# A compressed interaction network on one core: the first layer of the first chunk without rounded passes, stores on another queue, and the head of the first half moved in front of the last layer

## The chip, the cores and the metric

One core of a Trainium2 chip runs the whole program. The metric is the device time of one execution in microseconds (us); lower is better.

## The reference, cut to what matters

```python
e = stack of 39 table rows per sample          # (B=1024, F=39, D=16)
h = e
for i, (W, b) in enumerate(zip(Ws, bs)):       # three layers
    z = einsum('bfd,bgd->bfgd', e, h)          # all products of field pairs
    cur = relu(einsum('bfgd,fgl->bld', z, W.reshape(F, Fk, 128)) + b)
    if i != 2: h, direct = cur[:, :64], cur[:, 64:]
    else:      direct = cur
z = concat(directs).sum(-1)                    # (1024, 256), summed over D
h = concat([z, dense_ctx])                     # 256 + 16 columns
h = relu(h @ W_top1 + b_top1)                  # 512
h = relu(h @ W_top2 + b_top2)                  # 256
y = h @ W_top3                                 # (1024, 1)
```

## The kernel before, in words

The 1024 x 16 columns (sample, dimension) are cut into 32 chunks of 512 columns (32 samples). For each chunk, the embedding rows are gathered by GpSimd (POOL, `emb`), stored to a DRAM buffer (`x_rows`, by `store_rows`), and loaded again in three arrangements: `x_self`, `x_shift` (layer 0; 39 x 3 rows of 7 tiles) and `x_quad` (layers 1 and 2; ten tiles). Chunk c+2 is loaded while chunk c is computed.

A layer is a list of jobs, each of one or two tiles of 128 x 512. VectorE (DVE) makes the product z of a job; TensorE (PE) multiplies it with the weights and accumulates all tiles of the layer in one PSUM bank (`contract`). The string `JOBS` gives the order and the kind of each job: in "2S2", the job starts at tile 2, is of kind S and has two tiles. Kind N (`z_nat`) is a plain fp32 matmul, which the trace shows as two instructions a tile. Kinds S and Q are split: ScalarE (ACT) rounds z to `z_hi` (`split_hi`), DVE (S) or POOL (Q) subtracts to get `z_lo` (`split_lo`), and PE makes three single passes a tile: `z_hi` with `w_hi`, `z_hi` with `w_lo`, `z_lo` with `w_hi`. Below, a job is named by its string, for instance 2Q.

The order on PE is: layer 0 of chunk 0 (`first_jobs`), then for every chunk c layer 1 of c, layer 0 of c+1, layer 2 of c. ACT turns the bank of layers 0 and 1 into the next h: two activations `h_straight` (lines 487 and 488) and four `h_turned` (495).

POOL issues the gathers and makes the `z_lo` of the Q jobs, in one stream: before the first `z_lo` of chunk 0 it waits in `gather_rows` until chunk 1's stores have landed (`x_stored`), since their buffer is filled again by the gather of chunk 3.

SyncE (SP) issues the stores and loads in program order; ACT issues half of chunk 0's stores. The buffers of a kind form a ring, and the position in it is counted over the whole program.

The head ("top", line 731 `top`) runs in two halves of 512 samples. A half has seven outputs, n = 0 to 6: four of the first matrix (`hid1`), two of the second (`hid2`) and y. Its matmuls take `sum01` and `sum2`, the sums over D, and the 16 rows of `dense`. Weights come into `x_shift`, the dense rows into `x_quad[0]`; in the trace a matmul `...<-x_quad,x_shift` of 16 rows is the dense term, one of 128 rows belongs to the second matrix. After layer 1 of chunk 31, PE makes the four `hid1` outputs of the first half, then layer 2 of chunk 31, then the rest of the first half and the whole second half.

## Time and profile before

| | |
|---|---|
| three runs, us | 1237.27, 1240.84, 1242.11 (median 1240.84) |
| profiled execution, us | 1239.92 |
| its span in the trace, us | 1238.1 |
| PE busy, us (share) | 1195.5 (97%) |
| DVE busy | 1128.1 (91%) |
| POOL busy | 997.7 (81%) |
| ACT busy | 837.7 (68%) |

The span reaches from the first to the last instruction of the profile. Busy times are sums over an engine's instructions; an engine's idle time counts only where another one waits for it. The granted clock is the share of full speed that TensorE got: 1.0 is 2.4 GHz, 0.5 is 1.2 GHz.

### The profile page before, as it was taken

How to read it: one execution, taken by the hardware profiler on the slowest of the kernel's cores; microseconds unless marked ns; L12 is line 12 of the kernel's file. 1: busy time of each engine (PE TensorE's matmuls, PEld its weight loads, DVE VectorE, ACT ScalarE, POOL GpSimd, SP SyncE). 2: the span in 40 equal slices, each digit the busy share in tenths (PEclk: the TensorE clock that was granted, in tenths of full speed). 3: DMA queues.
4: the chain of work that ended last, by engine and by line, in shares of the span. 5: the costliest groups of instructions: out<-in, count | busy, mean ns of one | idle time of the engine just before them, and what ended most of it. 6: DMA issues, size and time to landing. Idle time of an engine off the chain costs nothing.

```text
span 1238.1 us, 17267 instructions
## 1 busy us (share of the span) xinstructions
PE 1195.5 (97%) x4056; PEld 766.4 (62%) x4056; DVE 1128.1 (91%) x1044; ACT 837.7 (68%) x1022; POOL 997.7 (81%) x643
## 2 busy tenths in 40 slices
PE   0799999999999999999999999999999999999998
PEld 0466666666666666666666666666666666666542
DVE  3699999999999999999999999999999999999830
ACT  2477766677777666777776677777666777776632
POOL 6688888888888889888888988888888988855530
PEclk9899999999999999999999999999999999999989
DMA  6887556556655555665556556655565666543100
GB/s 182 175 185 175 119 124 141 123 133 153 146 122 122 134 130 121 146 150 138 120 120 146 121 126 154 149 129 120 127 136 124 137 153 141 123 115 77 38 0 1
DMA packets 114763, 157.09 MB, mean 127 GB/s; under 512 B 80907, under 2 KB 86667, under 8 KB 106262
## 3 DMA queue, kind: packets, MB, share of 16 engines
q1 hardware_dynamic: 103494, 153.88, 54.1%
q0 software_dynamic: 10240, 2.64, 2.2%
q14 instruction: 44, 0.36, 0.1%
q8 instruction: 9, 0.15, 0.0%
q10 hardware_dynamic: 976, 0.06, 0.0%
HBM read 152.63 MB, written 3.87 MB: 126 GB/s over the span
## 4 chain that ended last, share of the span: by engine, by line
PE 93%; DMA 2%; POOL 2%; issue 1%; SPq 1%; ACT 1%; DVE 0%; POOLq 0%; DVEq 0%
PE ps_layer L696 90%; POOL emb L393 2%; PE self_ps L731 1%; DMA x_shift<-x_rows 1%; PE ps_layer L731 1%; DMA emb<-table,rows_all 1%; PE h_straight L731 1%; PE h_turned L731 1%; SPq L307 0%; SPq L301 0%; SPq L267 0%; DVE z_pool L608 0%; POOL z_lo L416 0%; ACT h_turned L495 0%; ACT z_hi L477 0%
## 5 line engine op out<-in xcount | busy, mean ns | idle before, releaser
L416 POOL TENSOR_TENSOR z_lo<-z_pool,z_hi 128x1024 fp32r<-128x1024 f32 x288 | 684.7, 2394 | 121.7 <-ACT z_hi L477 110.3
L696 PE MATMUL ps_layer<-z_nat,w_all 128*128 128x512 f32 (+1 forms) x1088 | 508.8, 597 | 31.3 <-DVE z_nat L608 31.3
L696 PE MATMUL ps_layer<-z_hi,w_hi 128*128 128x512 f32 (+1 forms) x960 | 471.6, 491 | 0.0
L696 PE MATMUL ps_layer<-z_hi,w_lo 128*128 128x512 f32 (+1 forms) x960 | 380.8, 397 | 0.0
L477 ACT ACTIVATE z_hi<-z_pool 128x1024 fp32r<-128x1024 f32 x288 | 303.2, 1053 | 80.1 <-DVE z_pool L608 70.7
L696 PEld LDWEIGHTS ps_layer<-z_nat,w_all 128*128 128x128 f32 (+1 forms) x1088 | 207.5, 191 | 207.7 <-issue 183.9
L477 ACT ACTIVATE z_hi<-z_ps 128x1024 fp32r<-128x1024 f32 (+1 forms) x192 | 196.9, 1026 | 199.6 <-DVE z_ps L608 194.3
L393 POOL DMA_INDIRECT emb<-table,rows_now x290 | 276.7, 954 | 66.5 <-issue 59.7
L696 PE MATMUL ps_layer<-z_lo,w_hi 128*128 128x512 f32 (+1 forms) x960 | 303.2, 397 | 3.8 <-DVE z_lo L615 3.5
L615 DVE TENSOR_TENSOR z_lo<-z_ps,z_hi 128x1024 fp32r<-128x1024 f32 (+1 forms) x192 | 235.0, 1224 | 12.0 <-ACT z_hi L477 12.0
L696 PEld LDWEIGHTS ps_layer<-z_hi,w_hi 128*128 128x128 f32 (+1 forms) x960 | 181.6, 189 | 88.9 <-issue 53.4
L608 DVE TENSOR_TENSOR z_nat<-x_quad,h_straight 128x1024 f32<-128x1024 f32 x192 | 230.3, 1213 | 6.3 <-ACT h_straight L488 6.3
L696 PEld LDWEIGHTS ps_layer<-z_hi,w_lo 128*128 128x128 f32 (+1 forms) x960 | 181.6, 189 | 87.7 <-issue 53.7
L608 DVE TENSOR_TENSOR z_pool<-x_quad,h_turned 128x1024 f32<-128x1024 f32 x192 | 233.0, 1214 | 0.0
L696 PEld LDWEIGHTS ps_layer<-z_lo,w_hi 128*128 128x128 f32 (+1 forms) x960 | 180.3, 189 | 49.4 <-DVE z_lo L615 4.2
L495 ACT ACTIVATE h_turned<-ps_layer,bias 32x512 f32<-32x512 f32 x256 | 164.9, 644 | 4.1
L608 DVE TENSOR_TENSOR z_ps<-x_quad,h_turned 128x1024 f32<-128x1024 f32 x128 | 156.5, 1222 | 0.0
L608 DVE TENSOR_TENSOR z_pool<-x_quad,h_straight 128x1024 f32<-128x1024 f32 x96 | 116.8, 1217 | 25.6 <-ACT h_straight L488 25.6
L608 DVE TENSOR_TENSOR z_nat<-x_shift,self_ps 117x1024 f32<-117x1024 f32 (+1 forms) x96 | 99.3, 1035 | 9.1 <-issue 4.7
L487 ACT ACTIVATE h_straight<-ps_layer,bias 64x512 f32<-64x512 f32 x64 | 41.5, 648 | 51.3 <-PE ps_layer L696 50.5
L638 DVE TENSOR_REDUCE sum<-r 128x512 f32 (+1 forms) x66 | 44.8, 679 | 7.7 <-ACT r L511 7.7
L488 ACT ACTIVATE h_straight<-ps_layer,bias 64x512 f32<-64x512 f32 x64 | 41.7, 652 | 0.8
(46 smaller groups left out, 287.0 us busy)
## 6 DMA issues: line engine op xcount, KB each, us to landing
x_quad<-x_rows SPq DMA_DIRECT2D x256, 256.0 KB, 4.5
x_shift<-x_rows SPq DMA_DIRECT2D x192, 156.0 KB
x_shift<-x_rows SPq DMA_DIRECT2D x96, 234.0 KB
x_quad<-x_rows SPq DMA_DIRECT2D x128, 128.0 KB
x_self<-x_rows SPq DMA_DIRECT2D x96, 78.0 KB
emb<-table,rows_now POOLq DMA_INDIRECT x290
x_rows<-emb SPq DMA_DIRECT2D x158, 20.0 KB
w_all<-w SPq DMA_DIRECT2D x2, 1280.0 KB, 9.2
```

The lines of the kernel that those rows point to most:

```text
L393: nc.gpsimd.indirect_dma_start(out=emb[slot][:, m * D:(m + 1) * D], out_offset=None, in_=table, in_offset=bass.IndirectOffsetOnAxis(ap=row ...
L416: nc.gpsimd.tensor_tensor(part(z_lo, job, c, q), z_of(job, c, q), part(z_hi, job, c, q).bitcast(F32), ALU.subtract).then_inc(lo_made[PSPLI ...
L477: nc.scalar.activation(part(z_hi, job, c, q), z_of(job, c, q), ACT.Copy).then_inc(hi_made[kind], 1)
L487: nc.scalar.activation(h[0][0:H, :], ps[layer][0:H, :], ACT.Relu, bias=bias[layer][0:H, :])
L488: nc.scalar.activation(h[0][H:P, :], ps[layer][0:H, :], ACT.Relu, bias=bias[layer][0:H, :]).then_inc(h_made[layer], 1)
L495: relu = nc.scalar.activation(h[1][k * R:(k + 1) * R, :], ps[layer][g, :], ACT.Relu, bias=bias[layer][g, :])
L608: nc.vector.tensor_tensor(z_of(job, c, q), x, h.rearrange("p (o n) -> p o n", o=1).broadcast_to([job.parts, job.n, CH]), ALU.mult).then_in ...
L615: nc.vector.tensor_tensor(part(z_lo, job, c, q), z_of(job, c, q), part(z_hi, job, c, q).bitcast(F32), ALU.subtract).then_inc(lo_made[DSPLI ...
L638: nc.vector.tensor_reduce(total[:, bass.ds(c * BC, BC)], r[:].rearrange("p (b d) -> p b d", d=D), mybir.AxisListType.X, ALU.add).then_inc( ...
L696: return nc.tensor.matmul(ps[bank][:], w[0:rows, at + t, :], v[0:rows, t, :], start=first and j is jobs[0] and t == 0, stop=last and j is ...
L731: mm = nc.tensor.matmul(top_bank(n)[0:w.shape[-1], :], w, v, start=first and k == 0, stop=last and k == len(terms) - 1)
```

## The change

Four things are changed.

1. Layer 0 of chunk 0 uses the string `FIRST`, in which job 2 is of kind N instead of S. All four jobs are plain fp32. In all chunks, `x_shift` arrives in four parts instead of three (tiles 0-1, 2-3, 4-5, 6), each with its semaphore.
2. Chunk 1's six stores are issued by ACT instead of SP, behind the six activations of h. SP issues all three parts of chunk 0's `x_quad` straight behind `x_shift`.
3. On PE, the second matrix and y of the first half stand in front of layer 2 of chunk 31, behind the four `hid1` outputs. ACT's activations for them are woven between its other work.
4. The dense rows and the last 16 rows of `w_top1` are loaded four times, at partitions 0, 32, 64 and 96, and the dense term of output m reads copy m. In the second half the four dense terms come first, then the four of `sum01`, then those of `sum2`.

```diff
+FIRST = "0N2 2N2 4N2 6N1"
-SHIFT_ENDS = (2, 4, T0)
+SHIFT_ENDS = (2, 4, 6, T0)
...
-        hid2 = z_pool
+        dense = [x_quad[0][g * R:g * R + DENSE, 8:10, :].rearrange("p t n -> p (t n)") for g in range(QUADS)]
+        wt1_dense = [wt1[g * R:g * R + DENSE, 2, :] for g in range(QUADS)]
+        hid2 = [x_quad[0][:, 4:4 + M2 // P, :], z_pool[0]]
...
-            load_quad(0, 0, 0)
-            emb_there(0, 1)
-            store_x(1, 1)
-            for g in quad_parts[1:]:
+            for g in quad_parts:
                 load_quad(0, 0, g)
...
-            for j in first_jobs:
-                if j.split:
-                    split_hi(j, None, 0)
             relu_h(0, first_jobs[-1], None)
             relu_h_turned(0)
+            act.wait_ge(emb_in[1], 16 * GATHERS)
+            store_rows(nc.scalar, 1, 1, 0, F, range(FL))
+            store_rows(nc.scalar, 1, 1, F, XROWS, range(WRAPS))
             for j in early:
                 split_hi(j, 0, 0)
...
-            pe.wait_ge(w_split_made, sum(j.split for j in first_jobs))
             contract(first_jobs, None, 0, 0, 1)
...
+            def from_dense(half_b, m, g):
+
+                return [(wt1_dense[g][:, m * P:(m + 1) * P], dense[g][:, half_b * CH:(half_b + 1) * CH])]
...
-                        pe.wait_ge(top_in, 8 * 16)
+                        pe.wait_ge(top_in, 14 * 16)
...
                         for m in range(M1 // P):
-                            top(m, maps01(0, m) + maps2(0, m))
+                            top(m, from_dense(0, m, m) + maps01(0, m) + maps2(0, m))
+                        hidden2(0)
+                        y(0)
                     contract(jobs2, c, q, 2, c + 1)
...
-            hidden2_y(0)
+            for m in range(M1 // P):
+                top(TOP + m, from_dense(1, m, m), last=False)
             pe.wait_ge(r01_used, CHUNKS + 2)
             for m in range(M1 // P):
-                top(TOP + m, maps01(1, m), last=False)
+                top(TOP + m, maps01(1, m), first=False, last=False)
```

The first place is ACT's stream at the start, from the last activations of chunk 0's first h to its first roundings (`emb` to `x_rows` are the stores). Before:

```order
L488 ACTIVATE h_straight<-ps_layer,bias 64x512
L495 ACTIVATE h_turned<-ps_layer,bias 32x512 x4
L477 ACTIVATE z_hi_0<-z_pool 128x1024
L477 ACTIVATE z_hi_1<-z_ps 128x1024
L477 ACTIVATE z_hi_1<-z_pool 128x1024
```

and of the change:

```order
L488 ACTIVATE h_straight<-ps_layer,bias 64x512
L495 ACTIVATE h_turned<-ps_layer,bias 32x512 x4
L269 DMA x_rows<-emb 32x10x16 x3
L269 DMA x_rows<-emb 32x9x16
L269 DMA x_rows<-emb 32x10x16 x2
L477 ACTIVATE z_hi_0<-z_pool 128x1024
L477 ACTIVATE z_hi_0<-z_ps 128x1024
```

The six stores now stand between h and the rounding of 2Q, the first `z_hi` that PE needs in layer 1.

The second place is PE's stream behind the fourth `hid1` output of the first half. Before:

```order
L731 MATMUL ps_layer<-sum,x_shift 128x512 x2
L696 MATMUL ps_layer<-z_hi_3,w_hi 128x512
L696 MATMUL ps_layer<-z_hi_3,w_lo 128x512
L696 MATMUL ps_layer<-z_hi_3,w_hi 128x512
L696 MATMUL ps_layer<-z_hi_3,w_lo 128x512
L696 MATMUL ps_layer<-z_lo_3,w_hi 128x512 x2
```

and of the change:

```order
L750 MATMUL ps_layer<-sum,x_shift 128x512 x2
L750 MATMUL self_ps<-x_quad,x_shift 128x512 x4
L750 MATMUL ps_layer<-x_quad,x_shift 128x512 x4
L750 MATMUL self_ps<-x_quad,x_self 1x512 x2
L714 MATMUL ps_layer<-z_hi_3,w_hi 128x512
L714 MATMUL ps_layer<-z_hi_3,w_lo 128x512
```

The ten matmuls of the second matrix and y come in front of layer 2.

The third place is PE's stream at the start of the second half, directly behind layer 2 or, before, behind y of the first half. Before:

```order
L731 MATMUL h_straight<-x_quad,x_shift 128x512
L731 MATMUL h_straight<-sum,x_shift 128x512
L731 MATMUL h_turned<-x_quad,x_shift 128x512
L731 MATMUL h_turned<-sum,x_shift 128x512
L731 MATMUL self_ps<-x_quad,x_shift 128x512
L731 MATMUL self_ps<-sum,x_shift 128x512
L731 MATMUL ps_layer<-x_quad,x_shift 128x512
L731 MATMUL ps_layer<-sum,x_shift 128x512
```

and of the change:

```order
L750 MATMUL self_ps<-x_quad,x_shift 128x512
L750 MATMUL ps_layer<-x_quad,x_shift 128x512
L750 MATMUL h_straight<-x_quad,x_shift 128x512
L750 MATMUL h_turned<-x_quad,x_shift 128x512
L750 MATMUL self_ps<-sum,x_shift 128x512
L750 MATMUL ps_layer<-sum,x_shift 128x512
L750 MATMUL h_straight<-sum,x_shift 128x512
L750 MATMUL h_turned<-sum,x_shift 128x512
```

Terms of 16 rows and of 128 rows no longer alternate.

## Rows read from the trace of the kernel before

**Rows 1.** The page's first part: busy us (share) and instructions of each engine

```profile
PE 1195.5 (97%) x4056; PEld 766.4 (62%) x4056; DVE 1128.1 (91%) x1044; ACT 837.7 (68%) x1022; POOL 997.7 (81%) x643
```

**Rows 2.** Stretches, PE alone: length, PE busy (instructions), granted clock, DMA share, GB/s

```profile
48.45:1169.10 1120.65, 1120.35 (x3896) 1.00 0.59 133
1169.11:1188.14 19.03, 16.17 (x24) 0.74 0.00 0
1188.14:1203.73 15.59, 15.59 (x56) 0.99 0.00 0
1203.73:1213.34 9.61, 8.83 (x21) 1.00 0.00 0
1213.34:1221.25 7.91, 7.91 (x17) 1.00 0.00 0
```

**Rows 3.** Timeline of the start: start, duration, engine, line, count, idle before

```profile
28.44 3.75 PE L696 MATMUL ps_layer<-z_nat,w_all 117*128 117x512 f32 x4 [28.44 <-DVE z_nat L608]
...
35.17 1.22 DVE L608 TENSOR_TENSOR z_nat<-x_shift,self_ps 117x1024 f32<-117x1024 f32 x1 [4.26 <-DMA x_shift<-x_rows]
...
37.44 0.68 DVE L608 TENSOR_TENSOR z_nat<-x_shift,self_ps 117x512 f32<-117x512 f32 x1
...
42.89 0.65 ACT L487 ACTIVATE h_straight<-ps_layer,bias 64x512 f32<-64x512 f32 x1 [10.92 <-PE ps_layer L696]
...
45.73 3.78 PE L696 MATMUL ps_layer<-z_nat,w_all 128*128 128x512 f32 x4 [2.88 <-DVE z_nat L608]
...
46.84 1.06 ACT L477 ACTIVATE z_hi<-z_pool 128x1024 fp32r<-128x1024 f32 x1
...
48.08 2.37 POOL L416 TENSOR_TENSOR z_lo<-z_pool,z_hi 128x1024 fp32r<-128x1024 f32 x1 [4.53 <-ACT z_hi L477]
...
51.02 1.02 PE L696 MATMUL ps_layer<-z_lo,w_hi 128*128 128x512 f32 x2
```

**Rows 4.** The chain that ended last, pieces of the start: start, us, what

```profile
29.13 9.52 DMA emb<-table,rows_all
...
50.19 12.73 DMA x_shift<-x_rows
```

**Rows 5.** Timeline: SP's stores of chunk 1 and POOL's wait for them

```profile
38.73 2.87 SPq L267 DMA_DIRECT2D x_rows<-emb  x6
...
43.35 0.19 POOL L388 COPY rows_now<-rows_all 128x10 int32 x1 [0.79 <-DMA x_rows<-emb]
```

**Rows 6.** Line 476, stretch 43 to 46 us: duration, first and last start

```profile
L476 ACTq EVENT_SEMAPHORE  x1: 17/17/17, 43.6 to 43.6; - x1
```

**Rows 7.** Stretches, all engines: clock, DMA share and GB/s at the end

```profile
32.00:36.00 4.00, 2.09 (x5) 1.17 (x4) 0.83 (x1) 0.00 (x0) 3.08 (x4) 1.00 0.99 188
...
48.00:52.00 4.00, 4.00 (x9) 2.45 (x8) 4.00 (x4) 2.08 (x2) 3.75 (x3) 0.52 0.91 204
```

**Rows 8.** Timeline of the end: SP, PE and ACT around the first half's head

```profile
1147.61 0.83 SPq L313 DMA_DIRECT2D x_shift<-w_top  x2
...
1169.11 1.12 PE L731 MATMUL self_ps<-x_quad,x_shift 16*128 16x512 f32 x2
...
1172.08 1.12 PE L731 MATMUL ps_layer<-x_quad,x_shift 16*128 16x512 f32 x2
...
1172.90 2.61 ACT L495 ACTIVATE h_turned<-ps_layer,bias 32x512 f32<-32x512 f32 x4
...
1177.97 1.81 PE L731 MATMUL self_ps<-x_quad,x_shift 16*128 16x512 f32 x2 [2.86 <-ACT x_quad L516]
...
1203.73 3.59 PE L731 MATMUL self_ps<-x_quad,x_shift 128*128 128x512 f32 x8
...
1211.54 1.88 PE L731 MATMUL self_ps<-z_pool,x_self 128*1 128x512 f32 x4 [0.78 <-ACT z_pool L516]
```

**Rows 9.** Timeline: PE in the `sum2` terms of the second half

```profile
1221.68 1.02 PE L731 MATMUL h_straight<-sum,x_shift 128*128 128x512 f32 x2
...
1222.54 1.02 PE L731 MATMUL h_turned<-sum,x_shift 128*128 128x512 f32 x2
```

More of the change, by code:

```diff
@@ L56, with layer_jobs @@
         2: "0Q2 2N2 4N2 6Q2 8N2 10S2 12Q2 14Q2 16S2 18Q2"}
-SHIFT_ENDS = (2, 4, T0)
+FIRST = "0N2 2N2 4N2 6N1"
+SHIFT_ENDS = (2, 4, 6, T0)
 QUAD_ENDS = (4, 6, TX)
-def layer_jobs(layer):
-    jobs = [Job(layer, int(g[:-2]), int(g[-1]), KINDS.index(g[-2])) for g in JOBS[layer].split()]
+def layer_jobs(layer, jobs=None):
+    jobs = [Job(layer, int(g[:-2]), int(g[-1]), KINDS.index(g[-2])) for g in (jobs or JOBS[layer]).split()]
     tiles = sorted(t for j in jobs for t in range(j.t0, j.t0 + j.n))
@@ L72, in plan @@
 def plan():
-    first, chunk = layer_jobs(0), layer_jobs(1) + layer_jobs(0) + layer_jobs(2)
+    first, chunk = layer_jobs(0, FIRST), layer_jobs(1) + layer_jobs(0) + layer_jobs(2)
     per = []
@@ L313, in load_top @@
                     sp.dma_start(wt1[:, k, :], w_top1[k * P:(k + 1) * P, :]).then_inc(top_in, 16)
-                sp.dma_start(wt1[0:DENSE, 2, :], w_top1[2 * P:, :]).then_inc(top_in, 16)
+                for g in range(QUADS):
+                    sp.dma_start(wt1_dense[g], w_top1[2 * P:, :]).then_inc(top_in, 16)
+                    sp.dma_start(dense[g], dense_t).then_inc(top_in, 16)
                 sp.dma_start(wt2, w_top2.rearrange("(k p) n -> p k n", p=P)).then_inc(top_in, 16)
@@ L318, in load_top @@
                 sp.dma_start(bt2, b_top2).then_inc(top_in, 16)
-                sp.dma_start(dense, dense_t).then_inc(top_in, 16)
             shift_parts, quad_parts = range(len(SHIFT_ENDS)), range(len(QUAD_ENDS))
@@ L516, in relu_top, with hidden1, hidden2, copy_y @@
                 nc.scalar.activation(to, top_bank(n)[:], ACT.Relu, bias=bias_m[:, m:m + 1]).then_inc(ps_m_read, 1)
+            def hidden1(half_b, m):
+                relu_top(half_b * TOP + m, hid1[half_b][:, m, :], bt1, m)
+            def hidden2(half_b, m):
+                relu_top(half_b * TOP + M1 // P + m, hid2[half_b][:, m, :], bt2, m)
+            def copy_y(half_b):
+                n = half_b * TOP + TOP - 1
+                act.wait_ge(ps_m_made, n + 1)
+                nc.scalar.activation(y_sb[:, half_b * CH:(half_b + 1) * CH], top_bank(n)[0:1, :],
+                                     ACT.Copy).then_inc(ps_m_read, 1)
             splits1, splits0, splits2 = [[j for j in jobs if j.split] for jobs in (jobs1, jobs0, jobs2)]
@@ L546, in body @@
                     split_hi(splits2[0], c, q)
+                    if end:
+                        act.wait_ge(top_in, 14 * 16)
+                        hidden1(0, 0)
                     relu_h_turned(1)
+                    if end:
+                        hidden1(0, 1)
                     split_hi(splits2[1], c, q)
@@ L550, in body @@
                     if end:
-                        act.wait_ge(top_in, 8 * 16)
-                        for m in range(M1 // P):
-                            relu_top(m, hid1[0][:, m, :], bt1, m)
+                        hidden1(0, 2)
                     split_hi(splits2[2], c, q)
+                    if end:
+                        hidden1(0, 3)
                     split_hi(splits2[3], c, q)
@@ L558, in body @@
                         relu_h(0, jobs0[-1], c)
-                    for j in splits2[4:]:
-                        split_hi(j, c, q)
+                    split_hi(splits2[4], c, q)
+                    if end:
+                        hidden2(0, 0)
+                    split_hi(splits2[5], c, q)
+                    if end:
+                        hidden2(0, 1)
+                        copy_y(0)
+                    split_hi(splits2[6], c, q)
                     if not end:
@@ L571, in _ @@
             blocks(act, body)
-            for half_b in range(2):
-                n = half_b * TOP
-                if half_b:
-                    for m in range(M1 // P):
-                        relu_top(n + m, hid1[1][:, m, :], bt1, m)
-                for m in range(M2 // P):
-                    relu_top(n + M1 // P + m, hid2[half_b][:, m, :], bt2, m)
-                act.wait_ge(ps_m_made, n + TOP)
-                nc.scalar.activation(y_sb[:, half_b * CH:(half_b + 1) * CH], top_bank(n + TOP - 1)[0:1, :],
-                                     ACT.Copy).then_inc(ps_m_read, 1)
+            for m in range(M1 // P):
+                hidden1(1, m)
+            for m in range(M2 // P):
+                hidden2(1, m)
+            copy_y(1)
         @block.vector
@@ L724, in top @@
             def top(n, terms, first=True, last=True):
-                if first and n < TOP and n >= 2:
+                if first and 2 <= n < TOP:
                     pe.wait_ge(ps_m_read, n - 1)
-                elif first and n >= TOP + 2:
-                    pe.wait_ge(ps_m_read, max(TOP, n - 3))
+                elif first and n == TOP:
+                    pe.wait_ge(ps_m_read, TOP)
+                elif first and n >= TOP + 4:
+                    pe.wait_ge(ps_m_read, n - 3)
                 for k, (w, v) in enumerate(terms):
```

15 lines of the change are left out of this document (8 added, 7 removed).

## The prediction

> **What bounds the kernel now.** I read the page's busy times first: PE is busy 97% of the span [rows 1]. Then the windows of PE show where the rest lies. From 48.45 to 1169.10 us PE idles 0.30 us in all [rows 2]: in the 32 chunks nothing but PE's own work sets the time, and a part of the change that leaves PE's start and end alone is worth nothing there. So only two places count: when PE begins its unbroken run, and what happens after 1169.1.
>
> The timeline of the start shows PE at the lower clock level and waiting. Two plain tiles take 3.75 us at 28.44, where the same four instructions of full speed take half of the 3.59 of eight [rows 3, 8]. Layer 0 ends with the activation at 42.89. PE starts layer 1 at 45.73 after 2.88 us of waiting, and reaches the `z_lo` of 2Q at 51.02; the granted clock is 0.52 in 48 to 52 us [rows 3, 7]. In the chain that ended last, the start hangs on two transfers: chunk 1's gather, 9.52 us behind its issue, and chunk 1's `x_shift`, 12.73 us behind its issue, at 62.92 [rows 4].
>
> At the end, the first half's head costs 19.03 us, of which PE is busy 16.17 at a mean clock of 0.74. The third output waits 2.86 us for ACT's reading of the first, since ACT has the four `h_turned` at 1172.90 and more in front of it, and PE comes back at the lower level [rows 2, 8].
>
> **The end, step by step.** Layer 2 now starts at 1188.14 and takes 15.59; the second matrix and y of the first half then cost 9.61, the first eight matmuls of the second half 7.91, the rest stays [rows 2].
>
> The four `hid1` outputs: one takes 2.97 us, from its dense term's start to that of the next (1169.11 to 1172.08) [rows 8]. ACT, whose readings take about 0.7 (0.65 for 64 rows in [rows 3]), now reads output 0 in front of `h_turned`, at about 1172.9, so output 2 doesn't wait, and `h_turned` ends 0.7 later (1176.2). Output 1 is read till 1176.9, in time for output 3 at 1178.0. PE ends them at 1169.11 + 4 x 2.97 = 1181.0. PE then waits for ACT's reading of the last one, as it does at 1211.54 for 0.78 us [rows 8]; I take 0.9, till 1181.9. No 2.86 us gap is left, so I take the full clock. The second matrix up to y's start takes 1211.54 - 1203.73 = 7.81, with the 0.78 wait for ACT in it, and y 1.80: 9.61 as now. Layer 2 begins at 1181.9 + 9.6 = 1191.5, 3.4 later than now, and ends at 1207.1. The second half begins there instead of at 1213.34: **6.3 us gained**.
>
> Behind the moved block on ACT stand the roundings for layer 2. They have cover: PE needs the last, 18Q, some 14 us after layer 2 begins, and ACT, then POOL (2.37) need under 4 us for it. If that cover were gone each us would cost one. DVE gets its `h_turned` 0.7 later, hidden by the same block. SP begins the loads of the head's data at 1147.61 at 0.4 each [rows 8]; six more make that 2.5 longer, and PE wants them at 1169.
>
> The second half's dense terms: alternating, eight matmuls take 7.91 [rows 2], about 1.0 each. The four `sum01` terms in a row take 0.86 each as in [rows 9], 3.4. No row shows four 16-row terms at four places of the array in a row. Bounds: 1.0, if they run side by side, and 4.2, if each costs what it does now. Plain back-to-back pace would be 3.4. I take the middle, 2.6, plus 0.2 for the change of form: 6.2 instead of 7.9, **1.7 gained** (0.1 to 3.3). The following wait for `sum2` has cover: ACT's and DVE's 0.7 each against over 4 us.
>
> The Trainium skill ("TensorE: Matmul & The Clock Gate", Packing small matmuls) says that matmuls of up to 32 rows in distinct row groups run at the same time, 3.07 times as fast for four. By it the four would take about 1.4 and the gain be 2.9; no row here shows it.
>
> **The start.** The last part of `x_shift` lands at 35.17 for three tiles [rows 3]. Tiles 4-5 come sooner, tile 6 at about the same 35.2, as the same bytes precede it; with 0.68 of product it is ready at 35.9. PE works from 28.44 without the gap for `z_hi` and `z_lo`: four tiles at the lower level until about 35.3. Then three tiles take 2.6 or 5.1 by the clock: layer 0 ends at 38 to 40.4 instead of 42.89. I take 38, since PE has been busy for 7 us by then.
>
> The six activations take 3.95 (42.89 to 46.84). Line 476's semaphore instruction, behind them in the program, ran at 43.6, inside them [rows 6]: ACT's queue runs ahead of its engine. So the six stores are issued at about 38.7 to 41.6, if the gather is there (about 38.7, as now), as SP's 2.87 us at 38.73 [rows 5]. If they hold ACT instead, they go out 3 us later.
>
> What is queued behind them: the rounding of 2Q, PE's first need. Without delay it is at 42.6 instead of 46.84. But POOL makes 2Q's `z_lo` only behind `gather_rows`, which waits for the stores' landing: now 1.75 us behind the last issue (43.35), and SP's bytes were through. Now all of chunk 0's `x_quad` (2.6 MB) with `x_shift` and `x_self` (1.9 MB) is in the queues from 22 us on; at 188 GB/s [rows 7] they last until about 46.5. The stores land at 43.4 at best, at 48.2 if they must wait for that. The copy, a wait and 2.37 of `z_lo` follow, 2.9 together: PE gets 2Q's `z_lo` between 46.3 and 51.1, instead of 51.02. I take the middle, 48.7: 2.3 gained. But PE again idles for 3 us there, its second restart. Now one restart (45.73) lasts at the lower level till about 51.9, that is 6.2 us; at 1178 it lasted 10.2. At the lower level a us gives half: 3.1 lost, against 0.4 lost now behind 51.02. Sum 2.3 - 2.7: **about nothing**, between +5 (no delay, no second restart) and -2.7 (landing at 48.2).
>
> The Trainium skill ("DMA: Bandwidth & Descriptors", Queues, rings and completion order) says that a DMA engine goes round the queue rows that have work, a packet from each, so ACT's stores would not wait for all of SP's loads. By it the landing would be nearer 45 than 48.2; no row here has stores on one queue against loads on the other.
>
> SP's loads for chunk 1 start behind the same landing, 48.2 at worst instead of 45.7. They have 1.9 MB to move and then land near 60.6, before the 62.92 of now, because chunk 0's loads are through. Three more loads a chunk on SP (0.4 each) lie beside a chunk's 35 us (1120.65 / 32) [rows 2].
>
> **Sum.** 6.3 + 1.7 + 0 = 8.0. The profiled execution took 1239.92 (span 1238.1), 0.9 below the median of 1240.84. 1239.9 - 8.0 = 1231.9; against the median **1232.8**.
>
> **The rivals.**
> 1. The start gains. The stores land by about 44, PE has no second wait and stays at speed: 3 to 5 more, 1228 to 1230. For it: nothing but the load on the queues delays them. Chance 0.22.
> 2. The start loses. The stores wait for `x_quad`, or hold ACT, or the lower level lasts as at 1178: 2 to 4.6 less, 1235 to 1237.5. For it: the gather landed 9.52 us late under the same load [rows 4]. Against: six small stores. Chance 0.20.
> 3. The clock falls in the 0.9 us gaps of the head, and the second matrix runs slowly as at 1178: up to 5 lost, about 1238, no change. Against: the 0.78 gap at 1211 kept 1.00 [rows 2, 8]. Chance 0.05.
> 4. Slower than before. ACT waits for chunk 1's gather behind all of `x_quad`. Each us of that landing past 42 delays 2Q's stores and `z_lo` by one; landing at 48.3 costs 8 with the clock and gives 1240. From 49 it is slower, from 55 by over 0.5% (about 1247). For it: the gather already was the slowest landing; against: its pieces came before `x_quad`'s bytes. Chance 0.04.
> 5. The four dense terms run side by side. It lies inside each case: 1.5 less, 1231.3 for the forecast. Chance 0.5 beside any case.
>
> **How the numbers follow.** The forecast's case holds 0.49, with 1230 to 1235. The range takes in most of rivals 1 and 2: 1226.5 to 1238. A change under 0.5% (6.2 us) can't be told from none in a measurement of this kernel, so faster is under 1234.6: 0.47 of the forecast's case, 0.22 of rival 1 and 0.07 of rival 2, 0.76. Slower is most of rival 4: 0.03. The rest is 0.21.
>
> **What would show it.** After: layer 0's last `h_straight` of chunk 0 near 38; POOL's copy between 43.4 and 48.2; PE's idle time before 2Q's `z_lo`; layer 2 of chunk 31 starting some 22.4 us behind the end of its layer 1, with clock 1.00; the eight first matmuls of the second half in 4.7 to 7.8. It would be wrong if the clock fell in the moved block, or if PE had a stall in layer 1 of chunk 0 beyond 3 us.

## The result, and the profile after

The changed kernel takes 1231.06 us (median of four runs, 1230.41 to 1231.99); the kernel before took 1239.52 beside it. The ratio is 0.9932, 95% interval 0.9908 to 0.9955. The profiled execution took 1230.62, its span is 1228.7, 9.4 less than before.

The page's first part, as [rows 1]:

```profile
PE 1185.5 (96%) x4054; PEld 763.0 (62%) x4054; DVE 1127.5 (92%) x1043; ACT 836.5 (68%) x1021; POOL 998.4 (81%) x643
```

The same stretches as [rows 2], for all engines (length, then busy time of PE, PEld, DVE, ACT, POOL; the granted clock, DMA share and GB/s at the end):

```profile
48.45:1170.07 1121.62, 1118.73 (x3891) 733.77 (x3891) 1092.36 (x1000) 801.32 (x966) 956.01 (x602) 1.00 0.60 133
1170.07:1192.42 22.35, 20.79 (x45) 7.08 (x44) 14.44 (x13) 14.21 (x19) 9.40 (x4) 1.00 0.00 0
1192.42:1207.66 15.24, 15.24 (x55) 10.12 (x54) 0.00 (x0) 1.65 (x2) 2.34 (x1) 1.00 0.00 0
1207.66:1212.27 4.61, 4.61 (x17) 1.94 (x17) 0.69 (x1) 0.69 (x1) 0.00 (x0) 1.00 0.00 0
1212.27:1228.70 16.43, 12.61 (x29) 4.54 (x27) 0.00 (x0) 4.71 (x7) 0.00 (x0) 1.00 0.01 1
```

The head of the first half starts at 1170.07 instead of 1169.11, so in these two traces the start has lost 0.96 us. From there to the second half it is 37.59 instead of 44.23 (1169.11 to 1213.34), at a clock of 1.00 throughout. The first eight matmuls of the second half, up to the first `sum2` term, take 4.61 instead of 8.34 (1213.34 to 1221.68 [rows 2, 9]). The last stretch is the same: 16.43 against 1238.1 - 1221.68 = 16.42. The sum is -0.96 + 6.64 + 3.73 = 9.41: that is the whole difference of the spans.

The timeline of the start, where [rows 3, 5] stood:

```profile
28.66 9.08 PE L714 MATMUL ps_layer<-z_nat,w_all 117*128 117x512 f32 x14 [28.66 <-DVE z_nat L626]
...
37.78 0.65 ACT L487 ACTIVATE h_straight<-ps_layer,bias 64x512 f32<-64x512 f32 x1 [12.91 <-PE ps_layer L714]
...
38.60 0.93 ACTq L269 DMA_DIRECT2D x_rows<-emb  x2
39.12 0.64 ACT L495 ACTIVATE h_turned<-ps_layer,bias 32x512 f32<-32x512 f32 x1
...
41.30 1.19 ACTq L269 DMA_DIRECT2D x_rows<-emb  x1
...
42.59 1.06 ACT L477 ACTIVATE z_hi<-z_pool 128x1024 fp32r<-128x1024 f32 x1 [0.86 <-DVE z_pool L626]
...
48.38 0.19 POOL L388 COPY rows_now<-rows_all 128x10 int32 x1 [5.72 <-DMA x_rows<-emb]
48.93 2.36 POOL L416 TENSOR_TENSOR z_lo<-z_pool,z_hi 128x1024 fp32r<-128x1024 f32 x1 [0.35 <-POOL rows_now L388]
...
51.34 1.22 PE L714 MATMUL ps_layer<-z_lo,w_hi 128*128 128x512 f32 x2 [5.70 <-POOL z_lo L416]
```

Layer 0 runs unbroken and its first activation comes 5.1 us earlier (42.89 before). ACT issues the stores between its activations, and its rounding of 2Q is 4.25 earlier (46.84 before). But POOL, which has had that `z_hi` since 43.65, stands at its copy until the stores land, 5.0 later than before, and PE gets 2Q's `z_lo` 0.32 later. The 5 us are all there, in PE's idle time at 51.34. The chain that ended last names the transfer, which takes 6.83 us from its last issue on (start, us, what):

```profile
41.30 6.83 DMA x_rows<-emb
48.93 2.37 POOL z_lo L416
51.34 1118.80 PE ps_layer L714 x3890
```

PE's windows there (length, busy, clock, DMA share, GB/s) show the lower level behind the wait: PE idles from 45.6, the clock falls in 47 to 48 and comes back only in 54 to 55:

```profile
47.00:48.00 1.00, 0.00 (x0) 0.83 0.00 0
48.00:49.00 1.00, 0.00 (x0) 0.50 0.00 0
...
54.00:55.00 1.00, 1.00 (x4) 0.76 0.84 230
```

The timeline of the end:

```profile
1170.07 1.12 PE L750 MATMUL self_ps<-x_quad,x_shift 16*128 16x512 f32 x2
...
1173.74 0.67 ACT L516 ACTIVATE x_quad<-self_ps,x_self 128x512 f32<-128x512 f32 x1
1174.44 2.62 ACT L495 ACTIVATE h_turned<-ps_layer,bias 32x512 f32<-32x512 f32 x4
...
1176.00 1.12 PE L750 MATMUL self_ps<-x_quad,x_shift 16*128 16x512 f32 x2
...
1182.78 3.70 PE L750 MATMUL self_ps<-x_quad,x_shift 128*128 128x512 f32 x8 [0.78 <-ACT x_quad L516]
...
1207.66 0.69 PE L750 MATMUL self_ps<-x_quad,x_shift 16*128 16x512 f32 x1
1207.67 0.69 PE L750 MATMUL ps_layer<-x_quad,x_shift 16*128 16x512 f32 x1
1207.68 0.69 PE L750 MATMUL h_straight<-x_quad,x_shift 16*128 16x512 f32 x1
1207.68 0.69 PE L750 MATMUL h_turned<-x_quad,x_shift 16*128 16x512 f32 x1
...
1208.74 1.12 PE L750 MATMUL self_ps<-sum,x_shift 128*128 128x512 f32 x2
```

ACT reads output 0 at 1173.74, in front of `h_turned`; output 2 starts at 1176.00 without the 2.86 us wait of [rows 8]. In the second half the four dense terms start within 0.02 us of each other, and the next term 1.08 us behind the first.

### The profile page after: what moved, and what is told of

Read it like the earlier page. It is cut to its first block, busy times and chain, and to the rows that moved or that the text cites. A ratio compares the mean times of both kernels' runs of the same rounds, so it can differ in the third digit from the quotient of the medians.

```text
span 1228.7 us, 17532 instructions
## 1 busy us (share of the span) xinstructions
PE 1185.5 (96%) x4054; PEld 763.0 (62%) x4054; DVE 1127.5 (92%) x1043; ACT 836.5 (68%) x1021; POOL 998.4 (81%) x643
## 4 chain that ended last, share of the span: by engine, by line
PE 96%; DMA 1%; POOL 1%; issue 1%; ACT 1%; SPq 0%; ACTq 0%; DVE 0%; POOLq 0%
PE ps_layer L714 93%; PE self_ps L750 1%; PE ps_layer L750 1%; POOL emb L393 1%; DMA x_rows<-emb 1%; PE h_straight L750 0%; POOL z_lo L416 0%; DMA emb<-table,rows_all 0%; DMA x_self<-x_rows 0%; ACT x_quad L516 0%; DMA bases_sb<-bases 0%; PE h_turned L750 0%; ACTq L269 0%; DVE z_nat L626 0%; ACT h_turned L495 0%
```

## The experiments

The kernel before was run beside each kernel on the same chip, and the ratio compares the two; its median is in the third column. Kernels with the same number there ran in one batch. Medians of different batches, the change's among them, compare less well: the kernel before itself goes from 1238.40 to 1241.38. Nothing of the computation is left out in any.

| run | median, us | the kernel before beside it | ratio (95%) | span |
|---|---|---|---|---|
| the change | 1231.06 | 1239.52 | 0.9932 (0.9908 to 0.9955) | 1228.7 |
| e_pool_first | 1226.84 | 1239.92 | 0.9901 (0.9878 to 0.9923) | 1225.0 |
| e_stores_sp | 1228.38 | 1239.92 | 0.9910 (0.9888 to 0.9931) | 1227.5 |
| e_first_split | 1230.74 | 1239.92 | 0.9925 (0.9902 to 0.9948) | 1229.4 |
| e_start_before | 1229.41 | 1239.92 | 0.9917 (0.9895 to 0.9938) | 1229.0 |
| e_dense_one_place | 1234.66 | 1241.38 | 0.9947 (0.9928 to 0.9966) | 1233.5 |
| e_layer2_first | 1230.73 | 1241.38 | 0.9919 (0.9897 to 0.9942) | 1229.3 |
| e_h_turned_first | 1236.87 | 1241.38 | 0.9972 (0.9955 to 0.9989) | 1235.2 |
| e_quad_late | 1230.62 | 1240.58 | 0.9918 (0.9895 to 0.9941) | 1229.2 |
| e_pool_split2 | 1227.53 | 1240.58 | 0.9894 (0.9876 to 0.9911) | 1224.7 |
| e_pool_before | 1241.93 | 1240.58 | 1.0003 (0.9986 to 1.002) | 1242.1 |
| e_weave_only | 1231.91 | 1240.58 | 0.9926 (0.9904 to 0.9948) | 1231.7 |
| e_pool_two | 1244.26 | 1238.40 | 1.0038 (1.0021 to 1.0054) | 1241.8 |

**The start: who holds PE at 51.34.** My theory was that the stores' late landing reaches PE through the order on POOL alone, and that it is late because of the loads that SP now puts in front. First POOL's order (e_pool_first):

```diff
-                    if more:
-                        gather_rows(c + 3, q + 3)
                     split_lo(lo1[0], c, q)
                     if more:
+                        gather_rows(c + 3, q + 3)
                         gather(q + 3, 0, 1)
```

> POOL makes the first z_lo of a chunk (2Q) in front of the gather of chunk c+3 instead of behind it, in every chunk; all else is the changed kernel. Theory A (the stores' late landing reaches PE only through POOL's order: copy at 48.38, z_lo at 48.93, PE waits 5.7 us): POOL's first z_lo starts at about 43.7, right behind ACT's z_hi (42.59 + 1.06), and PE has it at about 46.2; PE's gap before it is under 1 us, the clock stays at 1.00, and the time falls by 4 to 5 us, to about 1226 to 1227. Rival B (something else of the same age holds PE there, x_quad's late parts or the next layer 0's x_shift, which now also starts later because the gather of chunk 3 does): the 5.7 us gap shrinks but a new one of about the same sum comes within the first 20 us behind it, time 1230 to 1231. Rival C (the gather of chunk c+3 comes too late in the later chunks): over 1232.

The timeline:

```profile
43.84 2.38 POOL L416 TENSOR_TENSOR z_lo<-z_pool,z_hi 128x1024 fp32r<-128x1024 f32 x1 [0.88 <-ACT z_hi L476]
...
46.28 0.73 PE L713 MATMUL ps_layer<-z_lo,w_hi 128*128 128x512 f32 x2 [1.07 <-POOL z_lo L416]
...
48.00 0.19 POOL L388 COPY rows_now<-rows_all 128x10 int32 x1 [1.78 <-DMA x_rows<-emb]
```

The stores land as late as in the change (48.00), but 2Q's `z_lo` no longer waits for them: PE has `z_lo` 5.06 earlier, the head starts at 1166.38 instead of 1170.07, the median is 4.2 lower. Theory A holds, with a gap of 1.07 us at `z_lo` instead of under 1, and with two new waits of 1.39 and 0.67 us for the next two `z_lo`, which B had in kind but not in size. The cure and the change belong together, as the same edit in the kernel before shows (e_pool_before):

> The kernel before, with one edit: POOL makes the first z_lo of each chunk in front of the gather of chunk c+3. Theory A (the order on POOL matters only since the change: before it, POOL's copy ran at 43.35 and its z_lo then waited 4.53 us for ACT): no difference to the kernel before within 1 us, and the head of the first half starts at 1168 to 1170. Rival B (the order saves PE waits inside the 32 chunks too): over 2 us faster than before. The trace of before has 0.30 us of idle PE in the 32 chunks, which speaks against it.

No difference that the interval of the ratio shows, as expected: there ACT's `z_hi` was the last to come. The head starts at 1170.24, a little outside the expected 1168 to 1170.

Then the place of the stores (e_stores_sp): SP issues them again between the parts of `x_quad`, ACT has none.

```diff
-            for g in quad_parts:
+            load_quad(0, 0, 0)
+            emb_there(0, 1)
+            store_x(1, 1)
+            for g in quad_parts[1:]:
                 load_quad(0, 0, g)
...
-            act.wait_ge(emb_in[1], 16 * GATHERS)
-            store_rows(nc.scalar, 1, 1, 0, F, range(FL))
-            store_rows(nc.scalar, 1, 1, F, XROWS, range(WRAPS))
```

> Chunk 1's six stores go back to SP, between the first and the other two parts of chunk 0's x_quad, as before the change; the plain first layer, the four parts of x_shift and the new end stay. Theory A (ACT's queue behind all of x_quad makes the landing late): the stores land near 43.3 as before, POOL's copy is near 43.4, 2Q's z_lo reaches PE at about 46.3, PE's gap of 5.7 us goes below 1 us and the clock stays up; 4 to 5 us less than the changed kernel, about 1226 to 1227. Rival B (x_quad's later parts now come too late for the products of layer 1, since PE is 4 to 5 us earlier than in the kernel before): PE waits for DVE's z of the second and third job instead, and the gain is under 2 us, 1229 to 1231. Rival C (place of the stores is of no weight): 1231.

```profile
43.79 0.19 POOL L391 COPY rows_now<-rows_all 128x10 int32 x1 [0.77 <-DMA x_rows<-emb]
...
46.60 1.22 DVE L626 TENSOR_TENSOR z_nat<-x_quad,h_straight 128x1024 f32<-128x1024 f32 x1 [4.27 <-DMA x_quad<-x_rows]
```

The stores land in time, and the gap of PE is down to 0.93 us; but DVE now waits for `x_quad`'s second part, which A had left out. The gain is 2.7 us by the medians, between A and B. So one of the two transfers is late in either order. With POOL's order the late stores cost little; the late part of `x_quad` was not run with it.

Does the load in front of them delay the stores, or the queue? e_quad_late puts SP's wait for the gather between the parts of `x_quad`, with the stores on ACT:

```diff
-            for g in quad_parts:
+            load_quad(0, 0, 0)
+            emb_there(0, 1)
+            for g in quad_parts[1:]:
                 load_quad(0, 0, g)
```

> SP waits for chunk 1's gather between the first and the other two parts of chunk 0's x_quad, as before the change, but issues no stores; these stay on ACT's queue. Theory A (in the changed kernel the stores' packets began 3.2 us behind their issue because two more parts of x_quad were already in the DMA queues): parts 1 and 2 now come with or behind the stores, the stores land at 43.5 to 44.5 instead of about 46.7 to 48, POOL's copy runs before 45; but x_quad's later parts land near 49, so DVE waits for them as in the run with the stores on SP (4.3 us), and the time is 1228 to 1229.5. Rival B (it is ACT's queue itself that delivers late, or the six issues spread over the activations): POOL's copy still comes after 47, and the late x_quad is added: 1231 to 1233.

```profile
43.38 1.22 DVE L628 TENSOR_TENSOR z_nat<-x_quad,h_straight 128x1024 f32<-128x1024 f32 x1 [2.76 <-DMA x_quad<-x_rows]
...
47.54 0.19 POOL L390 COPY rows_now<-rows_all 128x10 int32 x1 [5.33 <-DMA x_rows<-emb]
```

The copy is hardly earlier, after 47 as B had it, PE waits 6.36 us for `z_lo`, and the time lies between A's and B's. The packet records of the three traces show where the time goes (1888 packets of 64 bytes each; us):

```
run          queue  first issue  first packet  last packet
e_stores_sp  SP     38.95        40.01         43.12
the change   ACT    38.60        41.76         46.66
e_quad_late  ACT    37.70        39.26         46.29
```

With less load in front the packets begin 1.6 instead of 3.2 us behind their issue: that part of A is right. But beside the parts of `x_quad` that SP issues at the same time the same packets take 7.0 us, where they take 3.1 on SP's queue with the loads behind them. The spread of ACT's issues is not the reason: the last one of e_quad_late ends at 40.7, the last packet 5.6 us later. In the change and in the seven runs that share its order of SP and ACT here, the first packet comes between 41.1 and 41.9, whether the issues begin at 38.2 or at 40.6, and the last one ends 0.9 to 1.0 us behind the last packet of `x_quad` (46.66 against 45.79 in the change). So there the stores are through only when the loads are. The load at their side fits all of this, but it is not shown as the cause. B, "the queue itself", is not excluded: from the last packet to POOL's copy it is 1.2 to 2.2 us on ACT's queue in the traces where POOL waits for the stores, 0.7 on SP's. No run had the stores on ACT's queue without loads.

Is the plain first layer worth anything? e_first_split makes job 2 of it 2S again; e_pool_split2 does so with POOL's new order.

```diff
-FIRST = "0N2 2N2 4N2 6N1"
+FIRST = "0N2 2S2 4N2 6N1"
...
+            for j in first_jobs:
+                if j.split:
+                    split_hi(j, None, 0)
             relu_h(0, first_jobs[-1], None)
...
+            pe.wait_ge(w_split_made, sum(j.split for j in first_jobs))
             contract(first_jobs, None, 0, 0, 1)
```

> Job 2 of chunk 0's layer 0 is split again (2S2: z_hi by ACT, z_lo by DVE), all else is the changed kernel: four parts of x_shift, stores on ACT's queue. Theory A (the 5 us that the plain layer takes off layer 0 are lost again, because the landing of the stores at 46 to 48 us decides when PE gets its first z_lo): the activation of h comes near 42 instead of 37.8, POOL's copy stays near 48.4 and PE's z_lo near 51.3 to 52; time equal to the changed kernel within 1.5 us. Rival B (the earlier layer 0 is worth its 4 to 5 us): 1235 to 1236.

> POOL's first z_lo stands in front of the gather, as in the run where that was the only edit (1226.84 us), and job 2 of chunk 0's layer 0 is split again. Theory A (the plain first layer is worth its time only where POOL no longer waits for the stores; with the wait, the two kernels with and without it measured 1231.06 and 1230.74): the first relu comes 2 us later (39.97 against 37.71), ACT's z_hi of 2Q at about 45.2 instead of 42.6, PE has z_lo at about 48.6 instead of 46.28; 2 to 2.5 us longer than with POOL's order alone, 1229 to 1229.5. Rival B (something else behind holds PE all the same): 1226.8.

```profile
39.97 0.65 ACT L487 ACTIVATE h_straight<-ps_layer,bias 64x512 f32<-64x512 f32 x1 [7.89 <-PE ps_layer L717]
...
51.52 1.22 PE L717 MATMUL ps_layer<-z_lo,w_hi 128*128 128x512 f32 x2 [4.04 <-POOL z_lo L416]
```

These are rows of e_first_split: layer 0 ends 2.2 later than in the change (A had expected 42, it is 39.97), PE's `z_lo` 0.2, and the time is that of the change. Theory A holds there in its main point. With POOL's new order A fails:

```profile
37.60 0.65 ACT L486 ACTIVATE h_straight<-ps_layer,bias 64x512 f32<-64x512 f32 x1 [6.26 <-PE ps_layer L716]
```

Layer 0 ends here at 37.60 (e_pool_split2) although job 2 is split, and the median is 0.7 above that of e_pool_first, the ratio 0.0007 below it: no difference. The two kernels' code is alike up to that activation; in 34 to 38 us the clock was 1.00 here and 0.68 in e_first_split. So most of the 2.2 us of e_first_split were the clock of one execution: its last six plain matmuls take 4.36 us, 2.74 here. No gain of the plain form shows. What brings layer 0 forward from 42.89 with job 2 still split is that PE has its `z_lo` at 34.26 instead of 37.58, which goes with the fourth part of `x_shift`, and that six plain matmuls take 2.74 instead of 4.25. No run had the three parts with the plain form.

e_start_before has all of the old start (2S, three parts, stores on SP) with the new end:

> The whole start is that of the kernel before (2S2, three parts of x_shift, stores on SP between the parts of x_quad), the end is that of the change (second matrix and y in front of layer 2, four copies of the dense rows). Theory A (the gain is all from the end, the start costs about 1 us, by the start of the first half's head at 1170.07 against 1169.11): 0.5 to 1.5 us faster than the changed kernel, 1229.5 to 1230.5. Rival B (the new start is worth some us, and the end less than the trace makes it): 1232 or more.

1229.41, 1.7 less than the change and just beyond A's range, on the side away from B. Its own trace, taken in its slowest execution (1230.80), has the head at 1170.34, no earlier than the change. In its own batch, e_first_split, the change with job 2 split, took 1230.74 (1228.42 to 1231.94, against 1228.76 to 1230.80), and the intervals of the ratios, 0.9895 to 0.9938 and 0.9908 to 0.9955, overlap. So a start that is worth some us is ruled out; that it costs 1 to 2 us is likely, but not shown.

**The end: which part gives what.** e_layer2_first puts the second matrix and y of the first half behind layer 2 again, on both engines, and keeps ACT's readings of `hid1` woven (the edit on PE; ACT's activations for the block move likewise):

```diff
...
-                        hidden2(0)
-                        y(0)
                     contract(jobs2, c, q, 2, c + 1)
 
             blocks(pe, body)
+
+            hidden2(0)
+            y(0)
```

> The second matrix and y of the first half stand behind layer 2 of chunk 31 again, on PE and on ACT; the four readings of hid1 stay woven into ACT's stream, and the second half is as in the changed kernel. Theory A (moving this block gave nothing by itself; the gain of 6.6 us comes from ACT's order at the four outputs, which takes the 2.86 us gap and the low clock away): the span from the start of the head to the start of the second half stays at 37.6 us, time equal to the changed kernel within 0.7 us, 1230.5 to 1231.5. Rival B (the block in front of layer 2 hides something that layer 2's first rounding or ACT's reading would cost otherwise): 1 to 4 us longer, 1232 to 1235.

PE's windows, from the head's start to the second half and over its first eight matmuls:

```profile
1171.11:1208.21 37.10, 35.65 (x99) 1.00 0.00 0
1208.21:1212.82 4.61, 4.61 (x17) 1.00 0.00 0
```

37.10 against 37.59: moving the block gives nothing. In front of layer 2 the second matrix has to wait 0.78 for ACT's reading of the last output (1182.78), which layer 2 hides where it stands first. In exchange the second half now waits 0.68 for ACT's copy of y, because the change gives its first output the bank in which y stood:

```profile
1208.21 0.69 PE L747 MATMUL self_ps<-x_quad,x_shift 16*128 16x512 f32 x1 [0.68 <-ACT x_shift L528]
```

The reverse, e_h_turned_first, keeps PE's order and lets ACT make `h_turned` first:

```diff
-                    if end:
-                        act.wait_ge(top_in, 14 * 16)
-                        hidden1(0, 0)
                     relu_h_turned(1)
-                    if end:
-                        hidden1(0, 1)
                     split_hi(splits2[1], c, q)
                     relu_direct1(q)
                     if end:
-                        hidden1(0, 2)
+                        act.wait_ge(top_in, 14 * 16)
+                        for m in range(M1 // P):
+                            hidden1(0, m)
                     split_hi(splits2[2], c, q)
-                    if end:
-                        hidden1(0, 3)
```

> ACT makes the four h_turned of chunk 31 and its last relu output before it reads any of the four hid1 outputs, as in the kernel before; PE's order is that of the changed kernel. Theory A (ACT's order is the cause): output 2 waits about 2.9 us for ACT's reading of output 0, the granted clock falls to 0.5 for some 10 us behind it, and the time is 6 us longer, about 1237. Rival B (the order on PE is the cause, with more work between the outputs and layer 2): the gap comes back, but not the low clock, or not its cost, 3 us or less, 1234.

```profile
1179.22 1.12 PE L745 MATMUL self_ps<-x_quad,x_shift 16*128 16x512 f32 x2 [2.85 <-ACT x_quad L516]
```

```profile
1170.36:1179.22 8.86, 6.00 (x14) 1.00 0.00 0
1179.22:1189.30 10.08, 9.30 (x13) 0.66 0.00 0
1189.30:1214.18 24.88, 24.10 (x74) 1.00 0.00 0
```

The timeline has the gap again, PE's windows the low clock behind it. It is 43.82 us up to the second half instead of 37.59. The median is 5.8 above the change and 6.1 above e_layer2_first, which ran beside it. The low clock lasted 6.8 us (1181.27 to 1188.10), not some 10. Theory A holds. And ACT's order alone, in the kernel before (e_weave_only):

```diff
+                    if end:
+                        act.wait_ge(top_in, 8 * 16)
+                        relu_top(0, hid1[0][:, 0, :], bt1, 0)
                     relu_h_turned(1)
+                    if end:
+                        relu_top(1, hid1[0][:, 1, :], bt1, 1)
                     split_hi(splits2[1], c, q)
                     relu_direct1(q)
                     if end:
-                        act.wait_ge(top_in, 8 * 16)
-                        for m in range(M1 // P):
-                            relu_top(m, hid1[0][:, m, :], bt1, m)
+                        relu_top(2, hid1[0][:, 2, :], bt1, 2)
                     split_hi(splits2[2], c, q)
+                    if end:
+                        relu_top(3, hid1[0][:, 3, :], bt1, 3)
```

> The kernel before, with one edit: ACT reads output 0 of the first half in front of its four h_turned, output 1 behind them, outputs 2 and 3 behind its next roundings, as in the changed kernel. PE's order is untouched. Theory A (this is the whole of the gain in the first half's head): the outputs come 2.97 apart without the 2.86 us gap, the granted clock stays at 1.00, the four end 6 us earlier; 5.5 to 6.5 us faster than the kernel before, ratio about 0.995. Rival B (the gain needs the second matrix in front of layer 2): under 3 us.

```profile
1170.54 1.12 PE L736 MATMUL self_ps<-x_quad,x_shift 16*128 16x512 f32 x2
...
1206.89 1.12 PE L736 MATMUL h_straight<-x_quad,x_shift 16*128 16x512 f32 x2
```

From the head to the second half it is 36.35 us, against 44.23 before and 37.59 in the change: the rest of the change's edits there (the moved block, the new banks, the copies) make the stretch 1.24 longer, in these two traces. The head starts 1.4 later than before in this execution, though the edit leaves the start as it was. The span is 6.4 less, the median 8.7, more than I expected. The ratio, 0.9926, can't be told from that of the whole change. By the spans, of one execution each, the change gains 3.0 us more.

The dense terms (e_dense_one_place):

```diff
-                top(TOP + m, from_dense(1, m, m), last=False)
+                top(TOP + m, from_dense(1, m, 0), last=False)
```

> In the second half all four dense terms read copy 0 of the dense rows and of the last 16 rows of w_top1, so all four stand at the same place of the array; all else is the changed kernel. Theory A (the four terms took 1.08 us in the changed kernel because they ran at the same time at four places): they now take about 0.85 each, 3.4 in all, as four terms of 128 rows in a row do; the first eight matmuls of the second half take 6.9 instead of 4.61 us and the time is 2.4 us longer than that of the changed kernel, about 1233.5. Rival B (what helps is only that terms of 16 and of 128 rows no longer alternate): no difference, 1231.

PE's windows: the four dense terms, the four `sum01` terms, the rest:

```profile
1208.24:1211.86 3.62, 3.62 (x9) 1.00 0.00 0
1211.86:1217.10 5.24, 5.24 (x10) 0.67 0.00 0
1217.10:1233.50 16.40, 12.61 (x29) 1.00 0.00 1
```

3.62 us instead of 1.08: theory A holds, in the change the four ran at the same time. What it did not foresee is that the clock falls right behind four terms of 16 rows in a row: the four `sum01` terms take 5.24 where the changed kernel needs 3.53 (1208.74 to 1212.27). So the whole is 3.6 by the medians instead of 2.4, and 3.9 against e_layer2_first, which ran beside it (1233.66 to 1235.36 against 1230.06 to 1231.08).

**One step too far.** With one `z_lo` in front of the gather PE still waited 1.39 and 0.67 us for the next two. e_pool_two puts two in front (the edit against e_pool_first):

```diff
                     split_lo(lo1[0], c, q)
+                    split_lo(lo1[1], c, q)
                     if more:
                         gather_rows(c + 3, q + 3)
                         gather(q + 3, 0, 1)
-                    split_lo(lo1[1], c, q)
```

> The changed kernel, with POOL's first two z_lo of every chunk in front of the gather of chunk c+3 (one of them was in front in the run that took 1226.84 us). There POOL stood idle for 1.78 us before its copy at 48.00 while ACT's second z_hi was there at 46.2, and PE waited 1.39 and 0.67 us for the second and third z_lo. Theory A (these waits too come from POOL's order): POOL makes the second z_lo at about 46.3 instead of 50.0, both waits go, 1.5 to 2 us less than with one in front, about 1225, with the same at the end. Rival B (the waits move: chunk 1's x_shift or x_self land later, or layer 1's products are then late): 1226.8. Rival C (in the 32 chunks the later gather makes a third z_lo late on POOL): PE idles inside the chunks, 1227 or more.

13 us slower than the changed kernel. The median is 1244.26. At the start PE's waits for `z_lo` fall from 3.1 to 2.0 us, less than A expected, and rival C holds, far beyond its "1227 or more". PE's own rows hardly show it; those of its weight loads do, at three places in each chunk (here one chunk):

```profile
633.93 0.30 PEld L713 LDWEIGHTS ps_layer<-z_lo,w_hi 128*128 128x128 f32 x2 [0.52 <-POOL z_lo L416]
...
639.98 0.30 PEld L713 LDWEIGHTS ps_layer<-z_lo,w_hi 128*128 128x128 f32 x2 [0.29 <-POOL z_lo L416]
...
647.26 0.30 PEld L713 LDWEIGHTS ps_layer<-z_lo,w_hi 128*128 128x128 f32 x2 [0.38 <-POOL z_lo L416]
```

The lines on who waits for POOL's `z_lo`, first with two in front, then e_pool_first (us, times):

```profile
  PEld ps_layer L713: 36.6, 88
```

```profile
  PEld ps_layer L713: 5.1, 5
```

The three places recur 36.3 us later (597.64 to 633.93), where a chunk of e_pool_first takes 35.63 (600.15 to 635.78, one `z_lo` of POOL to its next): 0.66 us a chunk, about 20 in 31 chunks at most. The head starts at 1183.17 instead of 1166.38, 16.8 later.

## Why the prediction was right, point by point

The forecast, 1232.8, was 1.7 us above the measured 1231.06, in its range and on its side. It had started from a median of 1240.84, while the kernel before took 1239.52 beside the change; the gain is 8.5 us by these medians and 9.4 by the spans, where 8.0 was forecast. Of its three terms one was right, one too small, one wrong in its parts. That the last two missed in opposite directions, by 2.0 and by 1.0, is luck. And one of the prediction's own signs of being wrong came: "a stall in layer 1 of chunk 0 beyond 3 us". It was 5.70.

- **The first half's head, 6.3 gained: 6.64.** Output 2 starts without a wait, ACT reads output 0 at 1173.74 (forecast 1172.9, with the head 0.96 earlier), the clock stays at 1.00, layer 2 starts 22.42 behind the head's start (22.4). The mechanism, ACT's reading in front of `h_turned`, is shown by e_h_turned_first and e_weave_only, both ways. That the moved block costs about the same on either side of layer 2 is shown by e_layer2_first. The prediction named both edits in one step; the experiments split them, and the moving is worth nothing. What the forecast missed, 0.34, is layer 2 itself: before, it began at the lower level (clock 0.99 over 15.59 us [rows 2]), now it takes 15.24. Rival 3 (the clock falls in the head's 0.78 gaps) did not come.
- **The dense terms, 1.7 gained: 3.73.** The step that was mis-sized is "I take the middle, 2.6": they take 1.08, the lower bound. Rival 5 was the case, and e_dense_one_place shows why. By the Trainium skill ("TensorE: Matmul & The Clock Gate", Packing small matmuls) an estimate of 1.4 came out for it; the trace agrees that they run at the same time, and is a little below. Another 0.4 is a misreading of mine: the window of 7.91 us ended before the eighth matmul did; from start to start the eight took 8.34. So the gain lies above the forecast's 0.1 to 3.3, and 4.61 just below the "4.7 to 7.8". The 8.34 is itself of one execution: in e_pool_before, with the same instructions, the clock fell among the eight and they took 12.75 (1212.46 to 1225.21).
- **The start, nothing: 0.96 lost.** Layer 0's end (38, measured 37.78) and the rounding of 2Q (42.6, measured 42.59) were right. The step "the stores land at 43.4 at best, at 48.2 if they must wait; I take the middle" failed: POOL's copy ran at 48.38, a little beyond the bad end. That end's condition held: SP's loads were through at 45.79 (46.5 forecast), and the stores' last packet ended behind them. 2Q's `z_lo` reached PE at 51.34, beyond the bound of 51.1. So "2.3 gained" was 0.3 lost. The cost of the second restart was too high in turn: 3.1 forecast, while PE ran at the lower level for 3 us behind 51.34, which is 1.5, against 0.4 before. 0.3 and 1.1 make 1.4; the 0.30 us that PE idled in the chunks before [rows 2] are gone (all 2.89 of idle time in the first window above lie ahead of 51.34), and 1.1 is near the 0.96 of the two traces. Two errors of opposite sign: it is rival 2 in its cause and, by luck, near the forecast in its size.
- The 0.96 is no measure of the new start by itself. In four traces with the old start (before, e_pool_before, e_start_before, e_weave_only) the head starts at 1169.11, 1170.24, 1170.34 and 1170.54; in four with the new one (the change, e_h_turned_first, e_dense_one_place, e_layer2_first) at 1170.07, 1170.36, 1170.64 and 1171.11. That is 0.5 apart in the mean, and the two groups overlap. Some of the scatter is chunk 1's `x_shift`: DVE's first product from its last part starts at 63.03 in the trace of before, and at 64.24 and 64.29 in e_pool_before and e_start_before, where PE then waits 1.1 us for `z_lo` instead of 0.30.
- The clock of the start: "PE at the lower clock level" at 28.44 is read from durations. The windows show a granted clock of 1.00 there, and for 32 to 36 us [rows 7]. But the trace of before has clock records only from 41.64 on, that of the change from 34.0 on, and a window ahead of the first record shows 1.00 all the same. So the level of PE's first matmuls rests on their durations alone.
- The rule that I cited for the landing, the Trainium skill ("DMA: Bandwidth & Descriptors", Queues, rings and completion order), by which the stores would not wait for all of the loads: e_quad_late agrees in that the packets begin 1.6 us behind their issue with loads under way. "Nearer 45 than 48.2" did not come: they ended at 46.3 and 46.7, and the copy stood at 47.5 and 48.4. In the change the last of them came behind the last of the loads, so in effect they did wait for them.
- ACT's issues do not hold its activations for long (39.12 to 41.74 for the four, 2.6 as before), and rival 4 (the gather late) did not come: the first issue is at 38.60.
- That POOL's order could be turned to avoid all this, worth 4 us, the prediction saw as a place ("POOL makes 2Q's `z_lo` only behind `gather_rows`") and not as a term.

What stays open: how much of the stores' delay is the completion on ACT's queue, what the fourth part of `x_shift` is worth by itself, and whether the new start as a whole costs anything.

## What to carry to other kernels

When work in front of a wait gets faster, list every wait that the consumer's supplier has in its own stream: 5 us of layer 0 went into a wait of POOL that had nothing to do with the product it was about to make, and putting that one product in front of the wait gave 4.2 us. Then look at the steady state before going on: the same move with two products cost 17 us against it in the 32 chunks, and only the weight loads' idle time showed it. Where an engine empties PSUM for TensorE, look at the order of its own stream at a change of phase before moving whole blocks: here, reading four outputs ahead of other work gave all of the 6.6 us, and the moved block none.

## What the runs showed of the hardware that I had not expected

- The same 1888 packets of 64 bytes took 3.1 us in SP's queue, in line with its loads, and 4.5 to 7.0 us on ACT's queue beside them (nine traces).
- Four fp32 terms of 16 rows at four places of the array take 1.08 us together, at one place 3.62; and behind the latter the granted clock falls to a mean of 0.67 for 5.24 us though PE had no gap.
- Alternating with terms of 128 rows, the clock stayed at 1.00 in the traces of before [rows 2] and of e_weave_only. In that of e_pool_before, whose instructions there are those of before, it fell 3.5 us into the second half and stayed down for 10.2 us. PE's last gap was the 0.78 us in front of y, which before has too. So the order of the terms does not decide it alone (PE alone: length, busy, clock, DMA share, GB/s):

```profile
1212.46:1215.95 3.49, 3.49 (x8) 1.00 0.00 0
1215.95:1226.19 10.24, 10.24 (x12) 0.50 0.00 0
```

- Kernels with the 2.9 us gap at the head spread widely: 17 runs of the kernel before lay within 1237.15 to 1244.78, 12 of e_pool_before within 1236.96 to 1243.96, ten of e_h_turned_first within 1233.59 to 1241.73. Without the gap, the four of e_weave_only lay within 1231.28 to 1233.58, the ten of e_pool_two within 1243.07 to 1244.99. The traces show two sources. Behind the gap the clock stayed down for 10.2 us in before (1178.28 to 1188.52), for 6.8 in e_pool_before and in e_h_turned_first. And it fell a second time in e_pool_before, in the rows above; that execution took 1243.96, the traced one of before 1239.92. What decides on the second fall is not shown. The median of the kernel before holds such executions, and that may be why e_weave_only gains 8.7 us by the medians where its one trace shows 6.4.
